# Self-attention scores from two-part stacks of 48 rows, two heads side by side

## What was changed

q and k are split into two parts of type fp32r (a float32 matmul type) instead of three of bf16. A stack holds three products (48 rows), and two heads stand side by side in the array, one in rows 0 to 47 and one in rows 64 to 111, each with two rows more for the shift in the second pass. The first pass goes by halves of at most 512 keys for a pair of heads, two halves in each of the 12 steps of a group; VectorE reduces both heads of a half in one instruction, and a small minimum joins the halves of long rows. The mask of the diagonal becomes four matmuls of 64 rows for a pair of heads. The parts are double-buffered in SBUF, split by one VectorE instruction straight from PSUM, and stored through ScalarE's queue. The loops over groups are unrolled.

```diff
-    parts_d = nc.dram_tensor("qk_parts", (3, 2, B, C, S), BF16, kind="Internal").ap()
+    parts_d = nc.dram_tensor("qk_parts", (2, 2, B, C, S), F32, kind="Internal").ap()
...
-                    qst = [sb(f"qst{s}", [P, GH, S], BF16, stacks) for s in range(GS)]
-                    kst = [sb(f"kst{s}", [P, GH, S], BF16, stacks) for s in range(GS)]
+                    qst = [sb(f"qst{s}", [P, HPAIR, S], F32R, stacks) for s in range(GS)]
+                    kst = [sb(f"kst{s}", [P, HPAIR, S], F32R, stacks) for s in range(GS)]
...
+HALVES = [(hp, qb, k0, min(CT, (qb + 1) * P - k0)) for hp in range(HPAIR) for qb in range(QB) for k0 in range(0, (qb + 1) * P, CT)]
+AHEAD = 3
...
+            def store_parts(c, j, out_):
+                for qk in range(2):
+                    dst = parts_d[j, qk, c // 2, :, c % 2 * CT:(c % 2 + 1) * CT].rearrange("(m p) t -> p m t", p=P)
+                    act.dma_start(dst, qp[c % 2][:, j, 2 * qk:2 * qk + 2, :].bitcast(F32)).then_inc(out_[c], 16)
...
-                    act.activation(qf[:, n, :], ps[:, 2 + n, :], ACT.Identity, bias=bqk[:, n:n + 1])
-                    ins = act.activation(qp[:, 0, n, :], ps[:, 2 + n, :], ACT.Identity, bias=bqk[:, n:n + 1])
+                    act.activation(qp[c % 2][:, 0, n, :], ps[:, 2 + n, :], ACT.Identity, bias=bqk[:, n:n + 1]).then_inc(hi_ready, 1)
...
-                do(dve.tensor_tensor(qr[:], qf[:], qp[:, 0], ALU.subtract))
-                dve.tensor_copy(qp[:, 1], qr[:]).then_inc(mid_ready, 1)
-                dve.tensor_tensor(qp[:, 2], qr[:], qp[:, 1], ALU.subtract).then_inc(lo_ready, 1)
+                for n in range(4):
+                    dve.wait_ge(hi_ready, 4 * c + n + 1)
+                    dve.scalar_tensor_tensor(qp[c % 2][:, 1, n, :], ps[:, 2 + n, :], bqk[:, n:n + 1], qp[c % 2][:, 0, n, :].bitcast(F32),
+                                             ALU.add, ALU.subtract).then_inc(lo_ready, 1)
...
-                for k0 in range(0, keys, 512):
-                    n = min(512, keys - k0)
-                    mm(ps[:, slot + k0 // 512, 0:n], lhsT, kst[s][0:KROWS, h, k0:k0 + n], True, False)
-                mm(ps[:, slot + d // 512, d % 512:d % 512 + P], identb[:], maskq[:], False, True).then_inc(m_ready, 1)
+                for a in range(2):
+                    rows = slice(HALF * a, HALF * a + SROWS)
+                    ins = mm(ps[:, slot + a, 0:n], qst[s][rows, hp, qb * P:(qb + 1) * P], kst[s][rows, hp, k0:k0 + n], True, not diagonal)
+                if diagonal:
+                    for r in range(2):
+                        for a in range(2):
+                            rows = slice(HALF * a, HALF * (a + 1))
+                            ins = mm(ps[:, slot + a, n - P:n], eye[rows, r, :], maskq[rows, r, :], False, r == 1)
+                ins.then_inc(m_ready, 1)
...
-                    pe.wait_ge(p_ready, g * (NST * GH) + (v + 1))
-                    mm(ps[:, bank, 0:n], kst[s][0:KROWS_M, h, kb * P:(kb + 1) * P], qst[s][0:KROWS_M, h, q0:q0 + n], True, True).then_inc(s_ready, 1)
+                if v + 1 >= S_SLOTS:
+                    pe.wait_ge(p_ready, v + 2 - S_SLOTS)
+                for a in range(2):
+                    rows = slice(HALF * a, HALF * a + SROWS_M)
+                    mm(ps[:, 4 + (v + a) % S_SLOTS, 0:n], kst[s][rows, hp, kb * P:(kb + 1) * P], qst[s][rows, hp, q0:q0 + n], True, True).then_inc(s_ready, 1)
...
-                dve.tensor_reduce(nmax[:, h * QB + qb:h * QB + qb + 1], ps[:, slot:slot + 2, :].rearrange("p a n -> p (a n)")[:, 0:keys], AX.X, ALU.max,
-                                  negate=True).then_inc(m_taken, 1)
+                dve.tensor_reduce(dst, ps[:, slot:slot + 2, 0:n], AX.X, ALU.max, negate=True).then_inc(m_taken, 1)
```

More of the change, by code:

```diff
@@ L32 @@
 SELF_SCALE = HD ** -0.5
[L34 to L39, removed]
+Q_RUNS = ((0, 2, 0), (2, 1, 1))
+K_RUNS = ((0, 2, 0), (2, 1, 0))
+HALF = P // 2
+HPAIR = GH // 2
+SROWS = 3 * HD
+SROWS_M = SROWS + 2
+STACK_DMAS = 2 * (len(Q_RUNS) + len(K_RUNS))
 QB = S // P
@@ L47, with slot_work @@
 assert all(kb * P >= qc * CT for qc, kb in STEPS[:NDIAG])
[L49 to L56, removed]
-TURN_STEP = CB + 1
-TURNS = NU + 3
+TURN_STEP = CB + 1
+HALVES = [(hp, qb, k0, min(CT, (qb + 1) * P - k0)) for hp in range(HPAIR) for qb in range(QB) for k0 in range(0, (qb + 1) * P, CT)]
+NHALF = len(HALVES)
+AHEAD = 3
+assert NHALF == 2 * NST
+NU = GH * QB
+def slot_work(step):
+    g, k = step // NST, step % NST
+    ahead_g, r = (step + AHEAD) // NST + 1, (step + AHEAD) % NST
+    work = [("max", ahead_g, 2 * r + i) for i in range(2) if ahead_g < NG]
+    if k == NST - AHEAD and 0 < g + 1 < NG:
+        work.insert(len(work) // 2, ("turn", g + 1, 0))
+    if k == TURN_STEP:
+        work.append(("out", g, 0))
+    if k == 1 and g >= 1:
+        work.append(("out", g - 1, 1))
+    return work
+WORK_FIRST = [("max", 0, i) for i in range(NHALF)] + [("turn", 0, 0)]
+WORK_EARLY = [w for step in range(-AHEAD, 0) for w in slot_work(step) if w[0] == "max"]
+WORK_ALL = WORK_FIRST + WORK_EARLY + [w for step in range(NG * NST) for w in slot_work(step)] + [("out", NG - 1, 1)]
+SLOT_NO = {w: n for n, w in enumerate(WORK_ALL)}
+assert len(SLOT_NO) == len(WORK_ALL)
 GS = 3
@@ L82 @@
 NCX = len(CX)
-CX_AFTER = {4 * n + 2: n for n in range(PAIRS)}
+CX_AFTER = {3 * n + 2: n for n in range(PAIRS)}
 T_LAG, PV_LAG = 3, 4
@@ L259, in wait_apart @@
             eng.sem_inc(passed_wait[name], 1)
[L261 to L291, removed]
         class Chain:
@@ L456, in _, with load_stacks @@
[L456 to L465, removed]
+            def load_stacks(g):
+                s, b = g % GS, g // GH
+                for st, qk, runs in ((qst, 0, Q_RUNS), (kst, 1, K_RUNS)):
+                    for j, n, part in runs:
+                        if qk == 0:
+                            src = parts_d[part:part + 1, qk].to_broadcast((n, B, C, S))
+                        else:
+                            src = parts_d[part:part + n, qk]
+                        src = src[:, b].rearrange("x (g a d h) t -> g a x d (h t)", a=2, d=HD, h=HPAIR)[g % GH]
+                        for a in range(2):
+                            sp.dma_start(st[s][HALF * a + HD * j:HALF * a + HD * (j + n), :, :].rearrange("p h t -> p (h t)").bitcast(F32), src[a]).then_inc(q_in[s], 16)
@@ new lines, in load_shift @@
+            def load_shift(g):
+                s = g % GS
+                sp.wait_ge(shift_ready, g + 1)
+                for a in range(2):
+                    for j in range(2):
+                        row = HALF * a + SROWS + j
+                        sp.dma_start(qst[s][row:row + 1, :, :].rearrange("o h (b q) -> o (h b) q", q=P).bitcast(F32),
+                                     nmp[NU // 2 * a:NU // 2 * (a + 1), j, :].bitcast(F32)).then_inc(shift_in[s], 16)
+            load_context_and_weights()
@@ L466, in _ @@
+            sp.wait_ge(ones_ready, 1)
+            for c in range(S // CT):
+                sp.wait_ge(hi_out[c], 32)
+                sp.wait_ge(lo_out[c], 32)
+            for g in range(GS):
+                load_stacks(g)
+            for c in range(S // CT, NCH):
+                sp.wait_ge(hi_out[c], 32)
+                sp.wait_ge(lo_out[c], 32)
+            load_shift(0)
             for g in range(GS, NG):
-                load_shift(g - 2, (g - 2) % GS)
+                load_shift(g - 2)
@@ L545, in _, with make_ones, fill @@
             do(pool.memset(mhalf[:], -0.5))
-            do(pool.memset(identb[:], 0.0))
-            do(tri(identb, ALU.not_equal, 1.0))
+            def make_ones(s):
+                for a in range(2):
+                    do(pool.memset(kst[s][HALF * a + 2 * HD:HALF * (a + 1), :, :].bitcast(F32), 1.0))
+            def fill(t, op, value, base):
+                do(pool.affine_select(out=t, in_=t, compare_op=op, fill=value, base=base, pattern=[[-1, t.shape[-1]]], channel_multiplier=1))
+            make_ones(0)
             for c in range(2):
                 powers(var_ready, rstd_ready, c, c % 2)
-            do(pool.memset(maskq[:], 0.0))
-            do(tri(maskq, ALU.is_ge, NEG))
+            pool.wait_ge(rstd_ready, 2)
+            for s in range(1, GS):
+                make_ones(s)
+            pool.sem_inc(ones_ready, 1)
+            do(pool.memset(eye[:], 0.0))
+            for r in range(2):
+                for base in (0, -HALF):
+                    fill(eye[:, r, HALF * r:HALF * (r + 1)], ALU.not_equal, 1.0, base)
+            powers(var_ready, rstd_ready, 2, 0)
+            do(pool.memset(maskq[:], 0.0))
+            for r in range(2):
+                fill(maskq[:, r, :], ALU.is_ge, NEG, HALF * r - HALF)
+            do(pool.memset(maskq[0:HALF], 0.0))
+            for r in range(2):
+                fill(maskq[0:HALF, r, :], ALU.is_ge, NEG, HALF * r)
             do(pool.memset(nmax[:], 0.0))
-            powers(var_ready, rstd_ready, 2, 0)
             do(pool.memset(vxt[:], 0.0))
@@ L741, in steps_from_2 @@
```

(169 more changed lines are left out.)

222 lines of the change are left out of this document (66 added, 156 removed).

## What the kernel has to compute

```python
h = _layernorm(x)
q, k, v = (h @ W + b for W, b in ((Wq, bq), (Wk, bk), (Wv, bv)))   # heads: (2, 16, 1024, 16)
att = jnp.einsum('bhqd,bhkd->bhqk', q, k) * (1.0 / np.sqrt(16))
att = jnp.where(causal, att, -inf)
y = jnp.einsum('bhqk,bhkd->bhqd', softmax(att), v)
x = x + y.transpose(0, 2, 1, 3).reshape(2, 1024, 256) @ Wo + bo
x = x + cross_attention(_layernorm(x), ctx_768)
x = x + experts(_layernorm(x))
```

## Where the time went without the edit

| what | value |
|---|---|
| median of 3 runs | 994.72 us (992.64 to 995.08) |
| profiled execution: its own time, its span | 995.29 us, 993.5 us |
| busy share of the span: PE, DVE, ACT, POOL | 88%, 55%, 50%, 31% |
| busy from 250 to 300 us: PE, DVE, ACT, POOL | 45.31, 34.56, 30.41, 14.76 of 50 us |
| busy from 75 to 100 us: PE, DVE, ACT | 10.49, 13.40, 5.57 of 25 us |
| granted clock of TensorE, 25 to 50, 75 to 125, 150 to 425 us | 1.00, 0.50, 1.00 |
| score matmul of the first pass, 96x512 bf16, mean | 419 ns |

### One profiled run, no edit

One profiled execution on the slowest core, in us unless ns is written; L12 is line 12 of the kernel. 1 busy time (PEld: TensorE's weight loads), 2 busy tenths in 40 slices (PEclk: granted clock), 3 DMA queues, 4 the chain that ended last, 5 costly groups with the idle time before them and its releaser, 6 DMA issues.

```text
span 993.5 us, 16040 instructions
## 1 busy us (share of the span) xinstructions
PE 872.4 (88%) x4926; PEld 527.6 (53%) x4927; DVE 549.8 (55%) x920; ACT 492.9 (50%) x1242; POOL 306.4 (31%) x724
## 2 busy tenths in 40 slices
PE   4963888998998998887999999998879969999996
PEld 2532433333333333274557566565666957888885
DVE  2845538667666765053554655556244655666662
ACT  2512035665666566724664553644033526666672
POOL 1290003212322312339554444545000510000057
PEclk9995579999999999997999999998989998999999
DMA  7333100111110200082000000000000284488234
GB/s 216 129 122 126 69 2 1 53 37 43 60 36 34 63 2 2 1 302 90 1 1 1 1 1 1 2 1 1 1 1 1 67 307 137 165 293 290 91 100 148
DMA packets 49064, 74.45 MB, mean 75 GB/s; under 512 B 5808, under 2 KB 41200, under 8 KB 47472
## 3 DMA queue, kind: packets, MB, share of 16 engines
q1 hardware_dynamic: 37616, 61.02, 18.4%
q10 hardware_dynamic: 9856, 8.53, 2.7%
q0 software_dynamic: 1536, 4.20, 1.3%
HBM read 52.95 MB, written 20.58 MB: 74 GB/s over the span
## 4 chain that ended last, share of the span: by engine, by line
PE 65%; DVE 13%; ACT 7%; POOL 5%; issue 5%; DMA 4%; SPq 1%; DVEq 0%; ACTq 0%; POOLq 0%
PE ps L923 58%; DVE nmax L1446 6%; PE ps L1157 3%; DMA qk_parts<-qp 3%; POOL xn_all L654 2%; ACT probs L726 2%; ACT px L783 1%; POOL expert_rows_in L645 1%; POOL x_all L661 1%; PE ps L930 1%; PE ps L1328 1%; PE ps L975 1%; DVE nmx L1515 1%; DVE stats L1372 1%; DMA x_all<-x_dram 1%
## 5 line engine op out<-in xcount | busy, mean ns | idle before, releaser
L1446 DVE TENSOR_REDUCE nmax<-ps 128x1 f32<-128x128 f32 (+7 forms) x256 | 182.7, 753 | 97.3 <-PE ps L923 95.4
L726 ACT ACTIVATE probs<-ps 128x512 f32<-128x512 f32 (+3 forms) x384 | 167.7, 498 | 100.3 <-PE ps L923 98.6
L587 POOL TENSOR_SCALAR_AFFINE_SELECT probs<-probs 128x128 f32<-128x128 f32 x256 | 73.7, 294 | 246.1 <-ACT probs L726 239.6
L923 PE MATMUL ps<-kst,qst 96*128 96x512 bf16 (+3 forms) x384 | 113.2, 356 | 38.2 <-DVE v_all L1422 22.2
L783 ACT ACTIVATE px<-ps,nmx 128x154 f32<-128x154 f32 x256 | 96.2, 388 | 94.5 <-DVE nmx L1515 94.5
L625 POOL TENSOR_SCALAR px<-px,rsx 128x128 f32<-128x128 f32 x256 | 91.5, 377 | 112.5 <-DVE rsx L1531 112.3
L923 PE MATMUL ps<-qst,kst 99*128 99x512 bf16 (+3 forms) x384 | 111.8, 331 | 10.9 <-ACT probs L726 7.6
L1706 DVE TENSOR_TENSOR wgu_l<-wgu,wgu_h 128x2048 fp32r<-128x2048 f32 x31 | 71.1, 2294 | 64.1 <-ACT wgu_h L847 64.1
L923 PE MATMUL ps<-probs,vp 128*32 128x512 f32 (+3 forms) x768 | 81.8, 498 | 0.1
L923 PEld LDWEIGHTS ps<-qst,kst 99*128 99x128 bf16 x384 | 32.7, 98 | 91.8 <-ACT probs L726 56.4
L847 ACT CAST wgu_h<-wgu 128x2048 fp32r x31 | 59.1, 1906 | 30.3 <-issue 23.0
(11 more groups left out here) (209 smaller groups left out, 1535.6 us busy)
## 6 DMA issues: line engine op xcount, KB each, us to landing
wgu<-wgu_dram SPq DMA_DIRECT2D x16, 1024.0 KB, 5.9
wdn<-wdn_dram SPq DMA_DIRECT2D x16, 512.0 KB, 7.3
qk_parts<-qp SPq DMA_DIRECT2D x24, 256.0 KB, 3.6
expert_rows_in<-zeros SPq DMA_DIRECT2D x31, 128.0 KB, 3.6
expert_rows_out<-yo ACTq DMA_DIRECT2D x31, 128.0 KB, 1.9
xg<-expert_rows_in ACTq DMA_DIRECT2D x27, 128.0 KB, 2.2
qst<-qk_parts SPq DMA_DIRECT2D x8, 384.0 KB
kst<-qk_parts SPq DMA_DIRECT2D x8, 384.0 KB
```

Of the source, the lines that this page charges most:

```text
L587: pool.affine_select(out=t, in_=t, compare_op=ALU.is_ge, fill=0.0, base=0, pattern=[[1, P]], channel_multiplier=-1).then_inc(cut_ready, 1)
L726: act.activation(probs[:, v % P_SLOTS, 0:n], ps[:, 4 + v % S_SLOTS, 0:n], ACT.Exp, scale=SELF_SCALE).then_inc(p_ready, 1)
L923: return pe.matmul(out_, lhsT, rhs, start=start, stop=stop, skip_group_check=True)
L1446: dve.tensor_reduce(nmax[:, h * QB + qb:h * QB + qb + 1], ps[:, slot:slot + 2, :].rearrange("p a n -> p (a n)")[:, 0:keys], AX.X, ALU.max, ...
```

## Measured

Change in run time: +0.92%.

The kernel took 1001.96 us (median of 8 runs, 998.99 to 1017.12) against 993.64 us for the kernel before on the same chip: ratio 1.0092, 95% interval 1.0061 to 1.0123, slower by about 0.9%. Medians are over all runs; a ratio leaves out runs in a slower state, here one (1017.12 us). The forecast was 925 us. The profiled execution of the changed kernel has a span of 999.6 us, 6.1 more than that of the kernel before.

What follows compares the result with a forecast made beforehand. The prediction took TensorE's program order to bound the loop over groups. From 995 us it took 51 for seven groups and 24 ahead of the loop, and added 5 for unseen handovers: 925 us, range 900 to 957.

Steps and rivals of the forecast that it cites:

- 51 us less: Seven groups with maxima in the loop: 7.3 us less each, 51 us in all.
- Pairs halve the score streams: Score matmuls of both passes: two heads run together in the array, halving the streams; mask and values stay.
- TensorE falls below VectorE, 28.5 us a group: Loop over groups: TensorE drops below VectorE's about 25 us; a group takes 28.5 us instead of 35.8.
- 24 us less ahead of the loop: Before the loop: earlier first pass and about 12 us from halved streams at clock 0.5, 24 us less.
- The start: Group 0's first pass: starts at 77 us instead of 88.95, through two buffers and a shorter split.
- The last group as before: Last group, without maxima of a next group: given no term in the sum, so no change counted.
- The way to the other side: Score pairs run one after the other, mask adds 2 us a group, larger parts eat start gain: 1,005 us; slower 0.05.

## Review

### Why the prediction was wrong

The main cause of the measured outcome, a kernel slower than before, is TensorE's granted clock. The change made the work ahead of the loop and in the last group such that TensorE ran at half speed (1.2 GHz) to 168 us in place of about 136, and again from 397 to 428 us, where it had kept full speed. The stretch from the start of the first pass to the start of the second, group 0 and the last group took 8.8, 3.5 and 12.3 us longer, more than the 7.9 us won at the start and the 11.2 us won in six middle groups. Two edits that leave the middle groups' matmuls and waits alone show it: with the last six context products in one block, as before the change, the kernel took 988.6 us; with unread matmuls added to the last group 992.2 us; with both 979.7 us, 22.3 less than the changed kernel's 1002.0, which is 1.2% faster than the kernel before (ratio 0.9883, 0.9851 to 0.9915). By the ratios to the kernel before, measured beside each, the two edits are worth 2.1%, about 21 us; in the profiled execution 12.4 us of it lie ahead of the second pass and 7.6 in the last group. Not all of the gain of the added matmuls alone is theirs: in that run the clock also came back 15 us earlier at the start of the loop by itself, and the last group went from 37.3 to 31.2 us.

The clock decides that the kernel became slower and not a little faster. The larger part of the miss is elsewhere: the seven groups with maxima were to take 51 us less and took 7.7 less, 43 us short; the work ahead of them was to take 24 us less and took 0.9 more, 25 short; the last group was not in the sum and cost 12.

The steps of the prediction, one by one:

- **Pairs halve the score streams.** Right for the streams, but not for all that a pair costs. The two matmuls of a pair start 3 ns apart in the trace (median at full clock), and a pair of 512 columns in the first pass holds TensorE for 0.24 us, as one fp32r matmul alone (0.23 us from 799.80 to 800.03 us, in the expert stage of the kernel before); with both heads in one row half the same pair took 0.46. A pair of the second pass holds it for 0.34 us, 0.10 more, and 0.57 in one row half. There the weight loads start only with the matmuls, at 0.19 us each, where the bf16 ones took 98 ns; over 24 such pairs that is some 2.4 us a group (an estimate), which the prediction had at nothing. That it is the weight load is read from the rows, and no run took it away. The Trainium skill, "TensorE: Matmul & The Clock Gate", section "Weight-path perf modes", says that the fast weight load is for types other than FP32, and the traces agree (200 against 98 ns on average). The Trainium skill, the same page, Part 3, puts the starts of packed matmuls about 4 ns apart, and the trace agrees (3 ns).
- **TensorE falls below VectorE, 28.5 us a group.** This is the step of the sum that failed first: groups took 33.9 us, 1.9 less than before in place of 7.3. TensorE did not fall below VectorE: its busy time went from 32.4 to 28.5 us a group, against 23.0 for VectorE. And the prediction looked at what keeps each engine busy and not at the ring between them. With three score banks the second pair of a step can't start before the first exponential has ended: 1.24 us, in which TensorE had 0.7 us of work. Then follow half, mask and values, 1.62 us, in which nothing of the next step may start. About half of what TensorE saved became waiting: for ScalarE 31.3 us from 150 to 395 us, where it was 6.4. With both first-pass halves of a step moved between its two pairs, into the gap, a long step fell from 2.86 to 2.67 us.
- **A second floor right behind it,** which the prediction did not look at: the loads of the stacks. The change wants them three steps earlier than a group's end, and they need 26.7 us from issue to use, so with the last steps as they are a group can't be much under 34 us. With the halves in the gap alone the kernel took 1010.5 us, since TensorE then waited for the load up to 2.5 us at a time and dropped to half clock behind it. With groups 3 to 7 loading no stacks of their own the same order had groups of 31.9 us in an execution of 983.2 us (the median was 991.7), and without the loads but in the changed kernel's order they stayed at 34.0 (1003.0). So the order of the work holds the groups, and the load would if the order did not; both had to go for 31.9, and 28.5 was not reached even then. Not all of those 2 us are the ring: the changed kernel's 3.4 us of half clock in each group fall on the step that turns the outputs, which takes 5.05 us, and 3.58 at full clock with the halves in the gap; no run separates the two. During most of the load 0.13 of the 16 DMA engines are busy at about 53 GB/s, two engines' worth. The Trainium skill, "DMA: Bandwidth & Descriptors", section "Rules for kernel authors", says of using all 16 engines that a slowest dimension of c under 16, a broadcast of c copies for one, confines a transfer to c engines; the outer dimension of the long loads is 2, and the trace agrees.
- **24 us less ahead of the loop.** The start was partly right: 7.9 us earlier where 12 were forecast (and from 88.12, not 88.95). The stores no longer held it, but the load of the first stacks did, for 28.21 us. The rest was wrong in sign: +8.8 us where 12 less were forecast. The prediction took the clock of 0.5 as a property of the stretch. It is one of the work: between 121 and 144 us the changed kernel alternates contexts with half-height pairs and stays at half clock, though TensorE is busy 24.20 of 25 us; the same contexts in one block of 10.2 us brought the full clock back.
- **The last group as before.** It was left out of the sum, and cost 12.3 us. With no maxima to run TensorE waits for ScalarE in most steps, 0.4 to 0.75 us at a time, and the clock falls; with 24 unread pairs added and the full clock it took 29.7 us in place of 37.3, still 4.8 more than in the kernel before.
- **The way to the other side** (pairs run one after the other, 1,005 us) came near the measured time by luck, for its mechanism is not what happened: the pairs do run together.

### What to carry to other kernels

Where engines hand work around a ring with few buffers, add up the ring (matmul, exponential, next matmul, what stands behind it in program order) before counting what a shorter stream saves; and look for the next floor, here a load that is wanted earlier than before. A change that takes work off TensorE has to be priced at both clocks, in the stretches without spare work too: here the lost clock cost more than the change won elsewhere.

### What the runs showed of the hardware

- In these rows being busy does not keep TensorE's clock. With both heads in one row half it was busy 90.00 of 90 us and granted 0.50; with pairs side by side and waits between them it was granted 0.95 over the middle groups. The Trainium skill, "TensorE: Matmul & The Clock Gate", Part 1, has the clock set by "how busy the PE has been recently"; by the busy time that a profile shows, this run disagrees.
- More work can be less time: 24 added pairs of matmuls in the last group took it from 37.3 to 31.2 us, and in the run with both edits to 29.7.
- Two fp32r matmuls of 512 columns in the two row halves held TensorE for 0.24 us, and for 0.46 in one row half; 0.10 us came on top where their weight loads started only with them.
- With both halves in the gap TensorE waited five times for a load, 1.0 to 2.5 us, and each wait went with 7 to 10 us at half clock (277.85 to 288.09 us for the one of 2.3 us). Middle groups with such waits took 37.1 us, those without the loads 31.9.
